# Keys and values computed in the node stage instead of the edge loop, with more buffers in both, in a graph, attention and expert layer on one core

### What does this kernel compute?

```python
xn = layernorm(x)                                # 6250 nodes x 256, 100000 edges (row, col)
# graph attention, 4 heads of 64
h = (xn @ W).reshape(N, 4, 64)
e = leaky_relu(h_l[row] + h_r[col], 0.2)         # h_l, h_r: (a * h).sum(-1)
att = exp(e - m[row]) / segment_sum(exp(e - m[row]), row)   # m: segment_max(e, row)
gnn = segment_sum(att[:, :, None] * h[col], row)
# linear attention, 8 heads of 64
q, k, v = split(xn @ Wqkv.T)                     # 512 columns each
k, v = inst_norm(k), inst_norm(v)                # over the 64 of a head
dots = einsum('bhnd,bhne->bhde', k, v)           # summed over all nodes
mix = (q @ dots / N) @ Wout.T + bout
x = x + gnn + mix
x = x + top2_of_8_experts(layernorm(x))          # 256 -> 512 -> 256
```

### Which lines change?

Keys, values, their normalisation and the product move from the edge loop to the node stage, one tile per pass; there they use their own buffers and two PSUM banks. Tiles of x have six buffers and are loaded four tiles ahead. The edge loop no longer loads features, has four aggregation banks, six weighted-row buffers and three turned one-hot buffers.

```diff
 LAG = 3
+AHEAD = 6
...
-        xin = sb("xin", [TP, 3, D])
+        xin = sb("xin", [TP, AHEAD, D])
         stats, mv = sb("stats", [TP, 6]), sb("mv", [TP, 2, 2])
         std, rstd = sb("std", [TP, 2]), sb("rstd", [TP, 2])
+        kstd = sb("kstd", [TP, 2 * MH])
         xn = sb("xn", [TP, 2, D])
+        xT = sb("xT", [128, 3, 2, TP])
...
-        SB, XB, HB = b[0:2], b[2:4], b[4:6]
+        SB, DB, XB, HB, KB, VB = (b[0], b[6]), b[1], b[2], b[3], b[4], b[5]
 
         @block.sync
         def _(sp):
+            def tile_in(i):
+                if i >= AHEAD:
+                    sp.wait_ge(xn_ready, i - AHEAD + 1)
+                sp.dma_start(xin[:, i % AHEAD, :], g.x[i * TP:(i + 1) * TP, :]).then_inc(x_in[i % AHEAD], 16)
+            for i in range(AHEAD - 2):
+                tile_in(i)
             for i in range(NT + 2):
-                if i < NT:
-                    if i >= 3:
-                        sp.wait_ge(xn_ready, i - 2)
-                    sp.dma_start(xin[:, i % 3, :], g.x[i * TP:(i + 1) * TP, :]).then_inc(x_in[i % 3], 16)
+                if i + AHEAD - 2 < NT:
+                    tile_in(i + AHEAD - 2)
                 if i >= 2:
                     o, k = i - 2, i % 2
                     sp.wait_ge(xt_copied, o + 1)
-                    sp.dma_start(g.xnt_d[:, o, :, :], xt[:, o % 3, :, :]).then_inc(xt_out[o % 3], 16)
+                    sp.dma_start(g.xnt_d[:, o, :, :], xT[:, o % 3, :, :]).then_inc(xt_out[o % 3], 16)
...
+            def invert(i):
+                v.wait_ge(kstd_ready, i + 1)
+                v.reciprocal(kvr[:, :], kstd[:, :]).then_inc(kvr_ready, 1)
+
+            def scale_values(i):
+                k = i % 2
+                v.wait_ge(kvr_ready, i + 1)
+                v.tensor_tensor(scl[:, :], kvr[:, 0:MH], kvr[:, MH:2 * MH], ALU.mult).then_inc(scl_ready, 1)
+                v.wait_ge(scl_ready, i + 1)
+                if i >= 2:
+                    v.wait_ge(dt_done, i - 1)
+                v.tensor_tensor(vs[:, k, :].rearrange("p (h f) -> p h f", f=MF),
+                                vc[:, k, :].rearrange("p (h f) -> p h f", f=MF),
+                                bc(scl[:, :].unsqueeze(2), [TP, MH, MF]), ALU.mult).then_inc(vs_ready, 1)
...
+            def variances(i):
+                v.wait_ge(kv_copied, 4 * i + 4)
+                v.tensor_reduce(var[:, :], sq[:, i % 2, :].rearrange("p (h f) -> p h f", f=MF), axis=AX.X, op=ALU.add).then_inc(var_ready, 1)
...
                 sort_step(SLOTS * i)
                 if i + 1 < NT:
                     moments(i + 1)
-                sort_step(SLOTS * i + 1)
+                if i >= 2:
+                    invert(i - 2)
                 if i + 1 < NT:
                     aggregate(i + 1)
+                sort_step(SLOTS * i + 1)
+                if i >= 2:
+                    scale_values(i - 2)
                 deviation(i)
                 sort_step(SLOTS * i + 2)
                 normalise(i)
                 sort_step(SLOTS * i + 3)
+                if i >= 1:
+                    variances(i - 1)
+            invert(NT - 2)
+            scale_values(NT - 2)
+            variances(NT - 1)
+            invert(NT - 1)
+            scale_values(NT - 1)
 
         @block.tensor
         def _(pe):
+            for q in range(4):
+                pe.matmul(DB[:, q * 128:(q + 1) * 128], g.zero[:, :], g.zero[:, :], start=True, stop=True)
...
+            def product(i):
+                k = i % 2
+                pe.wait_ge(vs_ready, i + 1)
+                for p in range(4):
+                    m = pe.matmul(DB[:, p * 128:(p + 1) * 128], vs[:, k, p * 128:(p + 1) * 128], kc[:, k, p * 128:(p + 1) * 128],
+                                  start=False, stop=True, skip_group_check=True)
+                m.then_inc(dt_done, 1)
+
             def turn(i):
                 pe.wait_ge(xn_ready, i + 1)
-                if i >= 2:
-                    pe.wait_ge(xt_copied, i - 1)
+                if i >= 1:
+                    pe.wait_ge(xt_copied, i)
                 for q in range(2):
-                    m = pe.transpose(XB[i % 2][:, q * 128:q * 128 + TP], xn[:, i % 2, q * 128:(q + 1) * 128], g.ident[0:TP, 0:TP])
+                    m = pe.transpose(XB[:, q * 128:q * 128 + TP], xn[:, i % 2, q * 128:(q + 1) * 128], g.ident[0:TP, 0:TP])
                 m.then_inc(xt_ready, 1)
 
             def table(i):
                 pe.wait_ge(xt_copied, i + 1)
-                if i >= 2:
-                    pe.wait_ge(tab_ready, i - 1)
+                if i >= 1:
+                    pe.wait_ge(tab_ready, i)
                 for q in range(2):
-                    m = pe.matmul(HB[i % 2][0:TP, 0:D + 2 * GH], xt[:, i % 3, q, :], g.wa[:, q, :], start=(q == 0), stop=(q == 1))
+                    m = pe.matmul(HB[0:TP, 0:D + 2 * GH], xT[:, i % 3, q, :], g.wa[:, q, :], start=(q == 0), stop=(q == 1))
                 m.then_inc(h_ready, 1)
 
+            def keys(i):
+                if i >= 1:
+                    pe.wait_ge(kv_copied, 4 * i - 2)
+                for q in range(2):
+                    m = pe.matmul(KB[0:TP, :], xT[:, i % 3, q, :], g.wkvT[:, q, 0:INNER], start=(q == 0), stop=(q == 1))
+                m.then_inc(kv_ready, 1)
+
+            def values(i):
+                if i >= 1:
+                    pe.wait_ge(kv_copied, 4 * i)
+                for q in range(2):
+                    m = pe.matmul(VB[0:TP, :], xT[:, i % 3, q, :], g.wkvT[:, q, INNER:2 * INNER], start=(q == 0), stop=(q == 1))
+                m.then_inc(kv_ready, 1)
+
             for i in range(NT):
-                if i >= 1:
-                    table(i - 1)
                 for a in range(3):
                     sort_turn(SLOTS * i + a)
                 turn(i)
+                if i >= 2:
+                    product(i - 2)
+                table(i)
                 sort_turn(SLOTS * i + 3)
-            table(NT - 1)
+                keys(i)
+                values(i)
+            product(NT - 2)
+            product(NT - 1)
...
+            def heads(i):
+                act.wait_ge(var_ready, i + 1)
+                act.activation(kstd[:, :], var[:, :], ACT.Sqrt, bias=g.eps[0:TP, :], scale=1.0 / MF).then_inc(kstd_ready, 1)
+
+            def keep(w, i):
+                bk, kept, used = ((KB, kc, dt_done), (VB, vc, vs_ready))[w]
+                act.wait_ge(kv_ready, 2 * i + (w + 1))
+                if i >= 2:
+                    act.wait_ge(used, i - 1)
+                act.copy(kept[:, i % 2, :], bk[0:TP, :]).then_inc(kv_copied, 1)
+                act.activation(sq[:, i % 2, w * INNER:(w + 1) * INNER], bk[0:TP, :], ACT.Square).then_inc(kv_copied, 1)
 
             deviation(0)
             for i in range(NT):
                 for a in range(3):
                     sort_turn(SLOTS * i + a)
+                features(i)
+                rows(i)
+                sort_turn(SLOTS * i + 3)
                 if i + 1 < NT:
                     deviation(i + 1)
-                features(i)
-                sort_turn(SLOTS * i + 3)
                 if i >= 1:
-                    rows(i - 1)
-            rows(NT - 1)
+                    heads(i - 1)
+                keep(0, i)
+                keep(1, i)
+            heads(NT - 1)
...
-        spare = sb("spare", [128, 1024 + 4 * TW + 1024 + 512])
-        xt = sb("xt", [128, 2, 2, TP])
+        spare = sb("spare", [128, 1024 + 6 * TW + 1024 + 768])
         oh = spare[:, 0:1024].rearrange("p (k c n) -> p k c n", k=2, c=4)
-        rhs = spare[:, 1024:1024 + 4 * TW].rearrange("p (k f) -> p k f", k=4)
-        at = 1024 + 4 * TW
+        rhs = spare[:, 1024:1024 + 6 * TW].rearrange("p (k f) -> p k f", k=6)
+        at = 1024 + 6 * TW
         dif, f1, f2, b1, mh, x, s, mx = (spare[:, at + n * 128:at + (n + 1) * 128] for n in range(8))
         z = x
-        oht = spare[:, at + 1024:at + 1024 + 512].bitcast(BF16).rearrange("p (k n) -> p k n", k=2)
+        oht = spare[:, at + 1024:at + 1024 + 768].bitcast(BF16).rearrange("p (k n) -> p k n", k=3)
...
-        KB, VB, DB, HB, TR, AB = b[0], b[1], b[2], b[3], b[4], b[5:8]
+        KB, DB, HB, TR, AB = b[0], b[1], b[2], b[3], b[4:8]
...
-            def features_in(u):
-                if u >= 2:
-                    sp.wait_ge(v_ready, u - 1)
-                sp.dma_start(xt[:, u % 2, :, :], g.xnt_d[:, u, :, :]).then_inc(xt_in[u % 2], 16)
...
-                for u in range(2 * m, min(2 * m + 2, NT)):
-                    features_in(u)
...
-            def attention(u, n):
-                if n == 9:
...
-                if c >= 4:
-                    v.wait_ge(agg_done, c - 3)
+                if c >= 6:
+                    v.wait_ge(agg_done, c - 5)
                 v.wait_ge(w_ready, m + 1)
-                v.tensor_tensor(rhs[:, c % 4, :].rearrange("p (h f) -> p h f", h=GH), gat[:, c % RING, 0:TW].rearrange("p (h f) -> p h f", h=GH),
```

(178 more changed lines are left out.)

### What does the profiler show before the change?

How to read it: one execution, slowest core, us unless ns; L and a number is a source line. 1 busy time by engine, 2 the same in 40 slices (tenths; PEclk the granted TensorE clock), 3 DMA queues, 4 the chain that set the end, 5 groups by cost and what they waited for, 6 DMA issues and landing times. The chain is left out here.

```text
span 2930.8 us, 39716 instructions
## 1 busy us (share of the span) xinstructions
PE 1774.7 (61%) x7294; PEld 1169.7 (40%) x7295; DVE 1567.7 (53%) x4382; ACT 1049.4 (36%) x3473; POOL 1132.8 (39%) x1169
## 2 busy tenths in 40 slices
PE   4234333167677677677677677574334329999980
PEld 3122222134444344444444344342333316666650
DVE  6655553455565565555555555462556525555543
ACT  0111111056556556556556566461111102222210
POOL 0000000677556556565556566400134343333330
PEclk8555555567777777777778777687665559999995
DMA  2111111544434434433434333606443432222218
GB/s 58 37 42 43 42 38 46 141 126 124 116 96 109 112 98 107 112 103 105 112 100 113 111 104 108 101 9 192 149 124 117 122 106 64 65 61 65 65 51 350
DMA packets 179041, 289.05 MB, mean 99 GB/s; under 512 B 51415, under 2 KB 129108, under 8 KB 178631
## 3 DMA queue, kind: packets, MB, share of 16 engines
q0 software_dynamic: 63040, 147.33, 19.2%
q1 hardware_dynamic: 108007, 125.25, 14.1%
q10 hardware_dynamic: 7840, 14.79, 1.5%
HBM read 225.39 MB, written 61.76 MB: 98 GB/s over the span
## 5 line engine op out<-in xcount | busy, mean ns | idle before, releaser
L707 POOL DMA_INDIRECT all_store<-table_d,mix_colidx x832 | 829.6, 997 | 1082.7 <-DVE mix_colidx L715 527.9
L1065 ACT ACTIVATE edge_spare<-all_store,edge_w 128x65 f32<-128x65 f32 x2496 | 637.3, 338 | 232.6 <-PE bank L1009 230.2
L1009 PE MATMUL bank<-edge_spare 128*128 128x260 f32 x1664 | 635.9, 511 | 33.9 <-DVE acc_acc L881 31.1
L881 DVE TENSOR_TENSOR acc_acc<-acc_acc,bank 128x260 f32 x832 | 346.6, 417 | 318.3 <-PE bank L1009 266.9
L1009 PEld LDWEIGHTS bank<-edge_spare 128*128 128x128 f32 x1664 | 367.6, 246 | 160.4 <-issue 116.5
L1195 POOL DMA_INDIRECT xs_d<-token_xf,token_posi x100 | 126.0, 1260 | 335.7 <-issue 225.1
L1544 POOL DMA_INDIRECT ys_d<-expert_y,expert_goali x106 | 106.0, 1000 | 287.5 <-DVE expert_y L1658 283.0
L1572 PE MATMUL bank<-all_store,expert_xsT 128*128 x424 | 203.8, 603 | 2.4 <-ACT expert_xsT L1611 1.2
L1586 PE MATMUL bank<-all_store,expert_hT 128*128 x848 | 200.7, 380 | 0.7 <-DVE expert_hT L1643 0.7
L492 PE MATMUL bank<-all_cst,node_xn 125*128 125x125 f32 x100 | 33.7, 440 | 259.8 <-DVE node_xn L457 259.8
L972 PE MATMUL bank<-edge_hl,edge_spare 128*128 x832 | 94.3, 178 | 140.7 <-issue 137.3
(11 more groups left out here) (268 smaller groups left out, 2946.5 us busy)
## 6 DMA issues: line engine op xcount, KB each, us to landing
expert_xs<-xs_d SPq DMA_DIRECT2D x106, 128.0 KB
all_store<-table_d,mix_colidx POOLq DMA_INDIRECT x832
mix_sort<-lrow_d SPq DMA_DIRECT2D x26, 512.0 KB, 4.0
edge_lbc<-lrow_d SPq DMA_DIRECT2D x26, 512.0 KB, 4.9
all_store<-in_L_ffn_W ACTq DMA_DIRECT2D x16, 512.0 KB, 10.5
table_d<-node_tab SPq DMA_DIRECT2D x50, 128.9 KB
sums_d<-acc_acc SPq DMA_DIRECT2D x1, 6370.0 KB, 20.9
token_sums<-sums_d SPq DMA_DIRECT2D x10, 634.8 KB
```

The lines of the kernel that those rows point to most:

```text
L707: pool.indirect_dma_start(gat[:, c % RING, :], None, g.table_d, bass.IndirectOffsetOnAxis(ap=g.colidx[:, c:c + 1], axis=0)).then_inc(gathe ...
L881: v.tensor_tensor(a, a, AB[c % 3][:, 0:TW], ALU.add).then_inc(acc_done, 1)
L1009: pe.matmul(AB[c % 3][:, 0:TW], oh[:, (c // 4) % 2, c % 4, :], rhs[:, c % 4, :], start=True, stop=True).then_inc(agg_done, 1)
L1065: ins = act.activation(rhs[:, c % 4, h * HW:(h + 1) * HW], gat[:, c % RING, h * HW:(h + 1) * HW], ACT.Copy, scale=w[:, m % 2, j:j + 1])
```

### How long did it take before?

| | |
|---|---|
| time, median of 3 | 2929.07 us |
| the profiled execution: its time, its span | 2932.48 us, 2930.8 us |
| mean granted TensorE clock, share of 2.4 GHz | 0.723 |
| busy share: TensorE, VectorE, ScalarE, GpSimd | 61%, 53%, 36%, 39% |
| 150 to 300 us (node stage): TensorE, VectorE, ScalarE busy; clock | 56.93, 84.44, 24.52 of 150 us; 0.51 |
| 800 to 1000 us (edge stage): TensorE, VectorE, ScalarE, GpSimd busy; clock | 144.78, 118.13, 116.98, 113.58 of 200 us; 0.73 |
| last part of the expert stage, slices 36 to 39 of 40: TensorE busy; clock | 9 tenths or more; 0.9 |

### Did it help?

Change in run time: -11.5%.

The changed kernel takes 2591.31 us, median of four runs (2586.22 to 2593.85), against 2929.22 us: a ratio of 0.885 (0.883 to 0.886), 338 us less. The profiled execution took 2593.85 us with a span of 2592.1 us, at a mean granted TensorE clock of 0.766.

The account below looks back on a forecast made before the run. The prediction took TensorE to set the node stage at 10 us per tile and GpSimd's gathers to limit the edge stage, taken at 45 us per batch. Sum: 2929 + 25 - 234 = 2720 us, range 2640 to 2830.

Parts of the forecast that it names:

- allowance: Edge stage: 45 us per batch taken instead of GpSimd's 40, as TensorE is idler and its clock may be lower.
- The edge wait: Edge stage: VectorE's 9.6 us wait per batch for rb, behind the load of features on the sync queue, goes.
- The edge pace after: Edge stage: GpSimd's gathers remain, 40 us per batch; taken as 45 us against 54, 26 x 9 = -234 us.
- The node stage: Node stage: keys, values and product come in, 10 us per tile taken against 9.5, 50 x 0.5 = +25 us.
- TensorE's sum: Node stage: TensorE needs about 8 us per tile at the upper clock, about 14.5 at the lower.
- The tile loads ahead: Node stage: loads four tiles ahead take away VectorE's wait for the tile load, 3.7 us of each 9.5 us period.
- The buffers: Edge stage: the fourth bank and the deeper buffers help to hold the 45 us batch rate; no separate size given.
- The slower case: Node stage TensorE stays at 1.2 GHz: +250 us, edge stage gives back only 156, 3023 us; chance of slower 0.08.
- What the move of work is worth: Edge stage: of TensorE's 39 us busy per batch, 16 are keys, values and product and go, with 4.6 of VectorE.

### Why was the prediction wrong, and where it was right?

The main cause of the 338 us is a wait on the sync queue that the change removed by taking the feature loads out of the edge loop. With only these loads put behind the loads of the resets, the rows that mark where a running maximum starts anew, and no work moved, the kernel took 2702.5 us, 222 us less. The rest came with keys and values leaving the edge loop (the stretch from first gather to last add fell from 1250.2 us to 1155.1, measured with the edge loop's old buffers) and with the node stage (31.5 us).

The prediction was 2720 us, from 2640 to 2830: +25 us in the node stage and -234 us in the edge stage. Measured were -31.5 and -309.5 us. Both terms failed, by 57 and by 75 us: the first for taking the wrong engine as the one that sets the tile, the second for an allowance that was not needed.

- **The edge wait.** The prediction said that VectorE's 9.6 us wait for a load of the resets (rb) in each batch came from a feature load ahead of it on the queue, and that it would go. Right: it is gone, and the queue's order alone moved a batch from 54 to 44.3 us.
- **The edge pace after.** The prediction named GpSimd's gathers as the next limit, at 40 us per batch, and then took 45 us because an idler TensorE would have a lower clock. The limit was right, the allowance was not: a batch takes 41.8 us. The granted clock did fall, from 0.75 to 0.70 between 700 and 1300 us, and the aggregation matmul went from 516 to 557 ns. But TensorE has slack, and GpSimd waited 11.9 us for it in 700 us. The stage gave 309.5 us and not 234. This term was mis-sized by 75 us.
- **The node stage.** The prediction took 10 us per tile from TensorE's work, +25 us; it was 8.7 us, and the first gather came 31.5 us earlier. The failed step is which engine sets the tile. Between 100 and 440 us VectorE is busy for 279.5 of 340 us, waits for 41.8 at the turns of the sort (TensorE transposes its data, ScalarE copies them back) and for 16.7 on the deviation of the keys and values, 338 in all; TensorE is busy for 259.9. Per tile that is 7.2 us of VectorE's work, 1.1 and 0.4 us of waits. That VectorE sets the tile is read from these waits; no run took its new work away alone. VectorE's rows from before would have come nearer: 5.3 us of work per tile (189.9 us in 36 tiles) and 2.3 us of new instructions are 7.6 us before any wait.
- **TensorE's sum.** The prediction gave it 8 us per tile at the upper clock; it was 6.7 us (259.9 in 39) at a granted clock of 0.90, where the stage had 0.53, and its passes of 512 columns take 0.47 to 0.51 us each. The 8 us do not come out of the prediction's own rows: 120.8 us in 36 tiles is 3.4 us at 0.53, the eight passes of 0.49 and eight of 0.25 are 5.9 us at 0.75, and scaled to 0.90 both together are about 7 us, an estimate. The 0.9 was read from a stage where TensorE is busy all the time; here it is busy for 76%, so that the same figure came out is in part luck.
- **The tile loads ahead.** The prediction took the 3.7 us wait off every tile for the loads four ahead. The wait was real (those loads alone, in the kernel before, gave 156 us), but in the changed kernel they do nothing: with three buffers and the loads at their old place it takes 2584.8 us. There each load is issued at most 3.0 us behind the statistics of the tile before it, where it was 5.5 us (median), since ScalarE writes its table rows a pass sooner; and the tile is long enough for it to land. Which of the two matters more was not tested.
- **The buffers.** The prediction said that the fourth bank and the deeper buffers help to hold the gathers' rate. They do not: without them the changed kernel took 2584.1 us.
- **The slower case.** It needed TensorE to stay at 1.2 GHz in the node stage. The granted clock was 0.90 there. The Trainium skill, "TensorE: Matmul & The Clock Gate", section The HAM clock gate, gives the upper level to a busy array and the lower one to an idle one; by that rule, the trace agrees, with 0.53 at 36% busy before and 0.90 at 76% after.
- **What the move of work is worth.** The prediction counted 16 us of TensorE's work per batch leaving the edge loop; its rows give 11.8 (two tiles of 5.9 us). It expected 45 us per batch afterwards, no less than the 44 that the wait alone leaves; measured were 44.3 and then 41.8. It did not ask what the change would be worth without the move. With both waits removed and no work moved the kernel takes 2543.7 us, a ratio of 0.871 to before against 0.885 of the change. In the edge loop, paced by gathers, keys and values cost 1.5 us per node tile (73 us in 50), 67 of the 73 as GpSimd's waits for TensorE; in the node stage, paced by VectorE, they cost 2.5 us (127 in 50).

### What carries over to other kernels?

In this kernel a load that waited for a buffer held up every load behind it on its queue; look for the wait under the queue's own name, ask what stands behind it, and put the loads whose buffers free early first, before moving any work. The wait alone says nothing: in the changed kernel the sync queue still waits 593.2 of 700 us, and none of VectorE's waits there is for a load. Price work by the engine that sets the stage it moves into: the same keys and values cost 1.5 us per tile in a stage paced by gathers and 2.5 us in one paced by VectorE, on which they put 2.3 us of instructions. When several parts of a change promise the same wait, it is paid for once: the tile loads ahead gave 156 us alone and nothing on top of the rest.

### What did the runs show of the hardware?

A waiting load is nearly invisible by its own row: a single load of features is listed with 0.33 us, and the time it held the queue is in the queue's waits, 688.0 us of 800 in the kernel before:

```profile
SPq L667 <- PE bank L954: 688.0, 29, 28.4
```

The Trainium skill, "Perfetto Trace Analysis", section DMA Instruction — HWDGE, says that the profiled window of such an instruction starts only when its semaphores are satisfied; by that rule, the trace agrees.

TensorE's granted clock could not be told from its busy share alone. Between 700 and 1300 us it was 0.81 at 474 of 600 us busy with the order of the queue mended and no work moved, 0.75 at 428 before, and 0.70 at 456 after; in the node stage after it was 0.90 at 260 of 340. What decides between these was not tested.
